# Two PSUM banks for the maxima and three for the small products, with a new placement of all work

**Profiler page.** The page is one execution under the profiler, slowest core; times in us unless marked ns, Lnnn a source line. Parts: engine busy times, 40 slices in busy tenths (PEclk is TensorE's granted clock), DMA queues, the critical chain, the costliest instruction groups (busy, mean ns, idle before and its releaser), DMA issues.

```text
span 1186.3 us, 33333 instructions
## 1 busy us (share of the span) xinstructions
PE 1046.0 (88%) x10350; PEld 643.9 (54%) x10416; DVE 890.9 (75%) x2525; ACT 660.8 (56%) x1458; POOL 610.1 (51%) x547
## 2 busy tenths in 40 slices
PE   3689999999999999999999999999999999989632
PEld 2245555555656556655656556655656556645322
DVE  3366676778888787878888787878888787867565
ACT  2336565665666565665666575565666565545310
POOL 3012262555557574855556574756556474748411
PEclk9689999999999999999999999999999999999855
DMA  2343424233242324143243334243243332230000
GB/s 85 98 123 84 114 80 120 66 94 106 78 120 79 108 85 123 48 122 91 78 120 86 104 83 122 57 124 80 78 122 86 102 86 77 68 93 10 19 18 18
DMA packets 81900, 102.43 MB, mean 86 GB/s; under 512 B 11700, under 2 KB 61364, under 8 KB 81844
## 3 DMA queue, kind: packets, MB, share of 16 engines
q1 hardware_dynamic: 81844, 101.72, 30.8%
HBM read 63.41 MB, written 23.07 MB: 73 GB/s over the span
## 4 chain that ended last, share of the span: by engine, by line
PE 28%; POOL 28%; issue 20%; DVE 15%; ACT 6%; POOLq 1%; DMA 1%; SPq 1%; DVEq 1%; ACTq 0%
POOL psum L570 8%; POOL prod L545 4%; PE ST L721 4%; POOL trs L637 3%; PE O L736 3%; PE MX L704 3%; POOL half L548 3%; POOL rs L637 2%; PE SH L772 2%; PE SH L764 2%; DVE masked L1069 2%; ACT xn L982 2%; PE SH L791 2%; PE SH L819 2%; PE SH L743 2%
## 5 line engine op out<-in xcount | busy, mean ns | idle before, releaser
L916 ACT ACTIVATE PT<-ST 128x512 f32<-128x512 f32 (+1 forms) x704 | 366.0, 556 | 80.2 <-PE ST L724 74.8
L1069 DVE CUSTOM_DVE_ANT_0 masked<-MX,maskrow 128x384 bf16<-128x384 f32 (+1 forms) x512 | 304.9, 616 | 79.5 <-PE MX L704 55.2
L570 POOL TENSOR_TENSOR psum<-PT 128x768 f32<-128x768 f32 x128 | 237.6, 1877 | 151.3 <-ACT PT L916 144.5
L721 PE MATMUL ST<-QT,KT 98*128 98x512 f16 (+1 forms) x704 | 239.8, 364 | 9.3 <-ACT PT L916 5.8
L704 PE MATMUL MX<-KT,QT 96*128 96x256 f16 (+3 forms) x1024 | 224.2, 302 | 12.7 <-DVE mx L1069 4.6
L736 PE MATMUL O<-PT,V 128*32 128x512 f32 (+3 forms) x2048 | 168.2, 440 | 5.4 <-ACT PT L916 5.1
L724 PE MATMUL ST<-masknegT,identb 128*128 128x128 bf16 x702 | 171.4, 244 | 0.0
L1074 DVE TENSOR_REDUCE mx<-MX 128x2 f32<-128x512 f32 (+1 forms) x192 | 131.3, 684 | 25.2 <-remote 16.2
L637 POOL TENSOR_TENSOR trs<-tvs,mhalf 128x16 f32<-128x16 f32 x30 | 87.3, 2911 | 109.9 <-DVE tvs L1218 109.9
L704 PEld LDWEIGHTS MX<-KT,QT 96*128 96x128 f16 x1024 | 89.2, 98 | 80.0 <-issue 13.4
L721 PEld LDWEIGHTS ST<-QT,KT 98*128 98x128 f16 x704 | 68.8, 98 | 107.1 <-ACT PT L916 56.2
(11 more groups left out here) (184 smaller groups left out, 1717.8 us busy)
## 6 DMA issues: line engine op xcount, KB each, us to landing
QT<-q_scratch SPq DMA_DIRECT2D x128, 256.0 KB, 4.0
adj_i<-adj SPq DMA_DIRECT2D x16, 1024.0 KB, 7.4
q_scratch<-qhi SPq DMA_DIRECT2D x64, 128.0 KB
q_scratch<-qlo SPq DMA_DIRECT2D x64, 128.0 KB
mrep<-nonzero_scratch SPq DMA_DIRECT2D x64, 128.0 KB
xin<-x SPq DMA_DIRECT2D x16, 256.0 KB, 4.3
x2ring<-x SPq DMA_DIRECT2D x16, 256.0 KB, 4.3
KT<-khi SPq DMA_DIRECT2D x128, 32.0 KB, 3.2
```

Source lines behind the costliest of these rows:

```text
L570: pool.tensor_tensor(psum[:, e0:e0 + ne], first, second, ALU.add).then_inc(added, 1)
L721: nc.tensor.matmul(bank, KT[:, n, P * t:P * t + P], QT[0:98, n, e0:e0 + ne, P * t:S], start=True, stop=False)
L916: nc.scalar.activation(PT[:, n % 2, a:a + ne * w], ST[:, (11 * n + c) % 2, 0:ne * w], ACT.Exp, scale=SCALE).then_inc(exp_done, 1)
L1069: nc.vector.tensor_tensor_reduce(out=masked[:, mx_bank(n, pos), 0:w], in0=MX[:, mx_bank(n, pos), 0:w], in1=maskrow[:, S - w:S], scale=1.0, ...
```

**Old kernel.**

| what | value |
|---|---|
| time, median of 3 | 1189.55 us (1185.74 to 1190.6) |
| profiled execution, its time | 1188.79 us |
| its span | 1186.3 us |
| mean granted clock of TensorE | 0.957 |
| TensorE matmuls busy | 1046.0 us (88%) |
| VectorE busy | 890.9 us (75%) |
| ScalarE busy | 660.8 us (56%) |
| GpSimd busy | 610.1 us (51%) |
| maxima on VectorE, L1069 and L1074 | 304.9 us and 131.3 us |

**Computes.**

```python
x = x + gnn(layernorm(x), adj, W_msg, W_upd, bias)
# attention and FFN layer, on layernorm(x):
sx = einsum('bsh,ndh->bnsd', x, hl_w) + hl_b
q = einsum('bnsd,neod->bneso', sx, wq)
k = einsum('bnsd,nod->bnso', sx, wk)
v = einsum('bnsd,nod->bnso', sx, wv)
att = softmax(einsum('bnesd,bntd->bnest', q, k) * d ** 0.5 + causal)
qkv = where(pad, 0, einsum('bnest,bntd->bnesd', att, v))
mixed = sum over e of qkv * softmax(gate(qkv))
hn = layernorm(mixed + resid)
hx = layernorm(fc2(relu(fc1(hn))) + hn)       # small dense layers, width 32
x = x + hx * softmax(hx @ fgate_w.T)
```

**Change tried.** One bank goes from MX to SH, with a pair of semaphores for it. The order of the maxima tiles, the slots of tiles, chunks, value products, additions and copies, the slots and banks of the small products, and the slots of VectorE, ScalarE and GpSimd work are all given new values. No operation is added, removed or resized.

```diff
 SLOTS = 16
-MX_BANKS = 3
+MX_BANKS = 2
 
 MAX_TILES = [
-    (2, 0, 1), (1, 0, 2), (3, 2, 1), (3, 1, 1), (2, 1, 1), (1, 2, 2), (3, 3, 1), (0, 0, 4), (3, 0, 1), (2, 3, 1),
+    (2, 0, 1), (3, 3, 1), (0, 0, 4), (1, 2, 2), (3, 0, 1), (3, 2, 1), (2, 1, 1), (1, 0, 2), (3, 1, 1), (2, 3, 1),
     (2, 2, 1),
 ]
-MAX_SLOT = [1, 1, 1, 4, 4, 7, 8, 12, 12, 12, 14]
+MAX_SLOT = [0, 0, 1, 3, 4, 7, 10, 10, 12, 13, 14]
 TILES = len(MAX_TILES)
 
 CHUNKS = [(0, e, 1) for e in range(4)] + [(1, e, 1) for e in range(4)] + [(2, 0, 2), (2, 2, 2), (3, 0, 4)]
-CHUNK_SLOT = [1, 1, 2, 2, 4, 4, 5, 6, 12, 13, 14]
+CHUNK_SLOT = [1, 3, 3, 4, 4, 5, 7, 8, 9, 11, 15]
 PT_OFF = [0, 2048, 3584, 4608]
 PT_W = 5120
 LAST_CHUNK = [3, 7, 9, 10]
 
-AV_SLOT = [10, 15, 15, 16]
+AV_SLOT = [12, 15, 16, 16]
 
 
 REST = (2, 3)
-ADD_SLOT, ADD_PARTS = 11, 2
+ADD_SLOT, ADD_PARTS = 12, 2
 
 
 USES = [
-    ("nat0", 0, 2, 1), ("mT", 0, 3, 0), ("nat1", 0, 4, 1), ("q", 0, 6, 0), ("L", 0, 7, 1), ("LT", 0, 11, 0),
-    ("xnT", 0, 11, 1), ("hu0", 0, 13, 0), ("hu1", 0, 14, 1), ("L", 1, 0, 0), ("q", 1, 1, 0), ("msg0", 1, 2, 1),
-    ("msg1", 1, 2, 0), ("nat0", 1, 3, 1), ("fxT", 1, 4, 1), ("nat1", 1, 4, 0), ("mT", 1, 5, 0), ("h1T", 1, 5, 1),
-    ("LT", 1, 7, 0), ("fxT_b", 1, 10, 1), ("h1T_b", 1, 14, 0), ("xn2T", 2, 0, 1), ("h2", 2, 1, 0), ("sxT", 2, 3, 1),
-    ("q", 2, 4, 0), ("h2_b", 2, 5, 1), ("L", 2, 5, 1), ("mT", 2, 10, 0), ("LT", 2, 10, 1), ("nat0", 2, 12, 0),
-    ("nat1", 2, 12, 1), ("kT", 2, 13, 0), ("L", 3, 0, 1), ("mT", 3, 2, 1), ("q", 3, 5, 0), ("foT", 3, 5, 1),
-    ("foT_b", 3, 7, 0), ("fg", 3, 9, 1), ("LT", 3, 10, 1), ("v", 3, 11, 0), ("nat0", 3, 12, 1), ("sxn", 3, 13, 1),
-    ("fg_b", 3, 14, 1), ("nat1", 3, 14, 1),
+    ("mT", 0, 1, 0), ("nat0", 0, 3, 0), ("L", 0, 4, 2), ("q", 0, 7, 2), ("nat1", 0, 9, 0), ("xnT", 0, 12, 0),
+    ("hu0", 0, 12, 1), ("LT", 0, 12, 2), ("hu1", 0, 15, 0), ("msg0", 1, 0, 1), ("q", 1, 2, 2), ("msg1", 1, 2, 0),
+    ("nat0", 1, 3, 2), ("mT", 1, 4, 0), ("L", 1, 5, 2), ("nat1", 1, 8, 1), ("fxT", 1, 9, 2), ("fxT_b", 1, 10, 0),
+    ("h1T", 1, 11, 1), ("h1T_b", 1, 11, 2), ("LT", 1, 12, 0), ("xn2T", 2, 0, 0), ("h2", 2, 1, 0), ("sxT", 2, 3, 2),
+    ("L", 2, 4, 1), ("mT", 2, 5, 1), ("kT", 2, 8, 0), ("q", 2, 10, 2), ("h2_b", 2, 12, 1), ("nat0", 2, 12, 1),
+    ("LT", 2, 12, 0), ("nat1", 2, 13, 1), ("q", 3, 0, 2), ("mT", 3, 1, 0), ("foT", 3, 4, 2), ("nat0", 3, 4, 1),
+    ("fg", 3, 6, 2), ("foT_b", 3, 7, 0), ("fg_b", 3, 7, 1), ("L", 3, 8, 0), ("v", 3, 11, 2), ("LT", 3, 13, 0),
+    ("sxn", 3, 14, 2), ("nat1", 3, 15, 0),
 ]
 
 PLACE_AT = (0, 3)
-V_SLOT, OM_SLOT = 7, 0
+V_SLOT, OM_SLOT = 3, 0
 
 VECTOR_AT = {
-    "stats": (0, 3), "upd0": (0, 14), "upd1": (0, 14), "agg0": (1, 2), "agg1": (1, 3), "x2": (1, 4),
-    "stats2": (1, 6), "nz": (2, 15), "gate": (2, 14), "gate2": (3, 2), "y": (0, 5), "xc": (0, 11), "var": (0, 15),
-    "xs": (1, 1), "nzf": (1, 8), "y2": (2, 1), "mean2": (2, 4), "xc2": (2, 4), "var2": (2, 9), "xs2": (2, 15),
-    "head": (3, 7), "head2": (3, 10), "out": (3, 13),
+    "stats": (0, 6), "upd0": (0, 14), "upd1": (0, 14), "agg0": (1, 1), "agg1": (1, 2), "x2": (1, 3),
+    "stats2": (1, 5), "nz": (3, 5), "gate": (2, 14), "gate2": (3, 1), "y": (0, 6), "xc": (0, 11), "var": (0, 14),
+    "xs": (1, 2), "nzf": (1, 15), "y2": (2, 1), "mean2": (2, 2), "xc2": (2, 2), "var2": (2, 6), "xs2": (2, 15),
+    "head": (3, 4), "head2": (3, 10), "out": (3, 14),
 }
 SCALAR_AT = {
-    "xn": (0, 9), "xn2": (1, 12), "adj": (0, 10), "lex": (3, 3), "sq": (0, 12), "sq2": (2, 6), "fex": (3, 9),
+    "xn": (0, 10), "xn2": (1, 13), "adj": (0, 12), "lex": (3, 1), "sq": (0, 14), "sq2": (2, 6), "fex": (3, 7),
 }
 POOL_AT = {
-    "rs": (0, 2), "rs2": (1, 5), "mix0": (3, 5), "mix1": (3, 7), "mix2": (3, 15), "mix3": (3, 15), "trs": (0, 13),
-    "g": (0, 13), "fx": (1, 3), "h1m": (2, 2), "trs2": (2, 13), "g2": (2, 14), "fo": (3, 3), "fmul": (3, 8),
+    "rs": (0, 7), "rs2": (1, 11), "mix0": (3, 6), "mix1": (3, 11), "mix2": (3, 12), "mix3": (3, 13), "trs": (0, 11),
+    "g": (0, 15), "fx": (1, 0), "h1m": (2, 2), "trs2": (2, 7), "g2": (3, 1), "fo": (3, 3), "fmul": (3, 11),
 }
 BANK = {(name, k): bank for name, k, _, bank in USES}
 
@@ -377,7 +377,7 @@
         MX = ctx.enter_context(nc.psum_tensor("MX", [P, MX_BANKS, 512], F32))
         ST = ctx.enter_context(nc.psum_tensor("ST", [P, 2, 512], F32))
         O = ctx.enter_context(nc.psum_tensor("O", [P, 512], F32))
-        SH = ctx.enter_context(nc.psum_tensor("SH", [P, 2, 512], F32))
+        SH = ctx.enter_context(nc.psum_tensor("SH", [P, 3, 512], F32))
 
 
         q_dram = nc.dram_tensor("q_scratch", (2, 2, D, NE, S), F16, kind="Internal").ap()
@@ -400,8 +400,8 @@
         k_in = [sem(f"k_loaded{n}") for n in range(NH)]
         m_in = [sem(f"max_loaded{n}") for n in range(NH)]
         mask_in = [sem(f"mask_loaded{n}") for n in range(NH)]
-        sh_full = [sem(f"shared_full{i}") for i in range(2)]
-        sh_free = [sem(f"shared_free{i}") for i in range(2)]
+        sh_full = [sem(f"shared_full{i}") for i in range(3)]
+        sh_free = [sem(f"shared_free{i}") for i in range(3)]
         mx_full = sem("max_scores_full")
         mx_free = sem("max_scores_reduced")
         st_full = sem("scores_full")
```

**Outcome.** New time over old: 1.0517, so slower.

The changed kernel takes 1250.57 us (median of 4 runs, 1249.38 to 1252.22) against 1190.07 us before: a ratio of 1.0517, 95% interval 1.0487 to 1.0547. It is about 61 us slower.

What follows compares the result with a forecast made beforehand. The prediction took TensorE to bound the steady stretch; 17 us saved on small-product bank waits minus 10 us of new maxima waiting gave 7 us less than 1190.07 us before, predicted as 1181 us, range 1153 to 1209 us.

Steps and rivals of the forecast that it cites:

- TensorE bounds the kernel in the steady stretch: In the steady stretch TensorE was taken as the limit, busy 133.0 of 140 us at full clock, VectorE 115.1.
- The third bank removes two thirds of the 8.6 us of waits for banks of the small products: Small products' third bank removes about two thirds of 8.6 us of TensorE waits per 276 us, some 17 us in all.
- the three waits that it named: TensorE waits for small-product banks: Lsb transpose 6.4 us, nat products 1.1, mx transpose 1.1, per 276 us.
- With one bank less a tile that comes close behind two others must wait: At the maxima, a third close tile waits for its bank: 0.15 us per head, 64 heads, about 10 us lost.
- The way to the other side: VectorE's bursts reach TensorE sooner with two maxima banks: 26 us lost against 9 saved, 1207 us; chance of slower 0.30.
- the main sum: Whole kernel: 17 us saved by the small products' third bank minus 10 us of new maxima waiting, 7 us less.
- Only the idle 7 us per 140 and the ends can change: Operations and sizes stay, so the change can affect only TensorE's idle 7 us per 140 and the ramps at either end.
- the new slots only spread the tiles: New slots hold at most two maxima tiles where there were three; no separate size was given.
- The ends move little: Start and end follow chains of dependencies and should move little; TensorE is mostly idle in the last 76 us.

**Why the prediction missed.**

The forecast was 1181 us, somewhat faster; measured were 1250.57 us. The main cause of the loss is the PSUM bank taken from the maxima, the scores whose row maxima VectorE reduces. In the old placement (the tables that say in which slot each piece of work stands) that bank alone costs 103 us: with two banks for the maxima and nothing else changed, the kernel took 1293.87 us against 1190.53. The rest of the change softens it and doesn't make up for it: with a third bank for the small products the kernel took 1283.37 us (the traces don't show where that gains), and the new slots, orders and banks bring it to 1250.57. The softening has a price of its own. The changed kernel with the third bank of the maxima given back, and the three of the small products kept, took 1229.79 us, against 1250.65 us for a control with two banks for the maxima (both keep the output O and small products in one bank). So in the new placement the bank is worth only 20.9 us, and the other 40 us of the 61 belong to the placement (with its third bank of small products), which is worse than the old one where the maxima have three banks and better where they have two. How the 61 us split between bank and placement depends on which is undone first; both orders are measured.

- *TensorE bounds the kernel in the steady stretch.* Held as a description before the change, and misled as a limit. In the new placement with three banks for the maxima, moving one group of value products behind another took 0.7 us per graph off their busy time, and the graph stayed at 68.9 us.
- *The third bank removes two thirds of the 8.6 us of waits for banks of the small products, some 17 us over the run.* Right for the three waits that it named, which went from 8.6 to 3.2 us over some 16.5 heads: the transpose of Lsb from 6.4 us to nothing, the nat products from 1.1 to 2.7, the transpose of mx from 1.1 to 0.5. But the update products now wait 3.0 us for the copy of xnT, where they didn't wait, so little of it reached the sum. What the bank is worth by itself isn't settled. In the old placement it came with 10.5 us less and no shorter middle graphs. In the new one, with three banks for the maxima, it came with 30 us less (1259.98 to 1229.79), and an untuned use of the two banks may be a part of that.
- *With one bank less a tile that comes close behind two others must wait, 0.15 us per head, 10 us in all.* The first of two steps that failed. The wait was named rightly, but the bank is worth 20.9 us in the new placement and 103 us in the old one, and 0.15 us was a guess with no row behind it. TensorE's products waited 2.5 us per graph for the reductions where they had waited 0.2, or 0.6 us more per head, and its weight loads 4.8 us per graph more. I sized it from the lengths of two instructions, a reduction of 0.55 to 0.69 us and a product of 0.38 us, as if VectorE were free to reduce each tile at once. But VectorE was busy 81% of the time before (77% after) with work in fixed order, and in the changed kernel a tile written at 603.13 us waited until 605.50 us for its turn. Over the 12 middle graphs the reduction of a tile started 1.27 us after the start of its last product on the mean, and took 0.64 us. The bank is held for the queue ahead of the reduction, more than for the reduction.
- *The way to the other side: VectorE works in bursts, and with two banks each burst reaches TensorE sooner, 1207 us.* This is the kind of wait that came, and the burst of statistics and residual sum named there stands ahead of one of the five waits per graph. The 26 us given there for the lost bank are near the 20.9 us measured, by luck, since 0.4 us per head was a guess too. It also sets 9 us saved against them where the main sum has 17, without a reason. What its sum lacked, like the main one, were the 40 us of the placement.
- *Only the idle 7 us per 140 and the ends can change, since the products stay the same; the new slots only spread the tiles.* The second step that failed, and in the new placement the larger: the sum had no term for the placement, which costs 40 us even with the bank of the maxima back. In the 12 middle graphs TensorE's busy time grew by 23.6 us with the same products, and its idle time by 21.3 us. Missing records of mask products make that division uncertain, but the value products, recorded in full, took 133.23 us against 126.35. Products that no longer follow each other closely are booked as longer busy time.
- *The ends move little.* True of the end (214.49 us after the last cast of the adjacency in both), wrong of the start, which took 16 us more. The placement does that and not the bank: the 4th cast (there is one per graph) came at 176.91 us before and at 193.16 us in the changed kernel, and at 193.82 us with three banks for the maxima. The first cast already starts at 19.5 us instead of 10.8, two slots of it by its new place. One piece of the delay is plain in the trace. The statistics of the first graph moved from slot 3 to slot 6, behind the placing of the weights, which stands in slot 3 and waits for their DMA. They began at 10.31 us instead of 3.79, and the first transposes at 15.39 us instead of 11.02. First before, then after:

```profile
3.79 0.87 DVE L1079 BATCH_NORM_STATS2 bst<-xin 128x6 f32<-128x128 f32 x4 [0.71 <-DMA xin<-x]
...
8.61 0.33 DVE L1039 TENSOR_TENSOR wk_s<-wp_s,blocks 128x128 f32<-128x128 f32 x1 [3.22 <-DMA wd_s<-w_d]
```

```profile
8.48 0.29 DVE L1039 TENSOR_TENSOR wk_s<-wp_s,blocks 128x128 f32<-128x128 f32 x1 [5.40 <-DMA wd_s<-w_d]
...
10.31 0.86 DVE L1079 BATCH_NORM_STATS2 bst<-xin 128x6 f32<-128x128 f32 x4
```

What stays open: which entries of the new placement carry its 40 us. By the traces, which are 43.6 us apart, 27.9 us lie in the 12 middle graphs and 16.9 us before them, and the end gives 1 us back. Putting the value products of a head together again gave at most 3.5 us, which is within the noise. The attention tables alone in the old kernel cost 86 us, more than the whole, so the halves depend on each other and the sum doesn't split by table. The late statistics at the start account for some 4 us by the trace; that wasn't tried by itself.

**What to carry to other kernels.**

The number of banks between two engines isn't priced by the length of the instruction that frees a bank. Look at how long a finished tile waits for its turn on the consumer, read from the timeline as the time from the product to the reduction. Here a consumer that is 80% busy with work in fixed order held a bank twice as long before the reduction as during it. A placement goes with its numbers of banks: with three banks for the maxima the old one was faster here, with two the new one. Before taking a bank from a busy ring, look for one that stands empty part of the time; here O's bank took small products as a second tenant, and the changed kernel kept its time (1250.65 against 1250.57 us). A saving on the busiest engine counts only if the loop is bound by that engine's work, so make it once and see whether the period follows. And before two busy times are compared, compare the numbers of records.

**What the runs showed of the hardware.**

- The same value products, 32 columns wide, took 1.32 us in one run of 24 records followed by other products of that width, 1.44 us followed by products of 128 columns (in a kernel with the new placement that keeps them together), and 0.78 + 0.79 us as two runs. A product of maxima of 512 columns was followed after 0.22 us by a score product and after 0.31 us by a value product. The Trainium skill, TensorEngine Tiling (Array Packing), Key Properties, says that a change of tiling mode drains TensorE. The traces fit that in direction, by about 0.1 us at a change into the narrow products, and don't prove it: the kernel before has the same 0.31 us ahead of a single-precision product of 128 columns (L857).
- TensorE's busy time isn't a measure of its work. The same products of 12 graphs took 790.0 us of busy time with two banks for the maxima in the new placement, and 787.1 us with three, while the 12 graphs took 840.1 and 822.8 us (both with O and small products in one bank, the traces that have every record). The Trainium skill, Perfetto Trace Analysis, Identifying the Most-Contended Engine, warns of this measure because pipelined products look smaller in a trace. Records count too: the changed kernel, just as fast as the first of these two, shows 779.3 us with 60 records of mask products fewer.

```profile
195.67:1035.80 840.13, 789.97 (x7780) 455.96 (x7779) 642.68 (x1845) 489.92 (x1088) 462.93 (x398) 1.00 0.33 90
193.82:1016.58 822.76, 787.13 (x7780) 459.81 (x7779) 640.30 (x1845) 488.83 (x1087) 462.76 (x398) 1.00 0.33 92
```

- A kernel with longer waits also got less clock. With one bank less for the maxima in the old placement, the granted clock fell to 0.52 for 3.4 us (1.2 GHz for most of it) after TensorE had been busy for 2.27 us of 4. Middle graphs at a granted clock of 1.00 took 72.28 us there, others at 0.98 up to 73.9 us. In the kernel before, all of the 12 middle graphs ran at 1.00.
